# State-space loop: C and the state on partitions 32 to 63, and the read-out of the state issued directly behind the product of B and C

## The edit

B and C, which the convolution leaves on partitions 0 to 31 and 32 to 63 of one tile, are now written by one activation into one tile `bc` of 64 partitions; C is written a second time, to partitions 0 to 31, for the product of B and C. The state, the state's product in PSUM and the decay of a chunk lie on partitions 32 to 63. The read-out of chunk n-1 is taken out of `mix` and issued in `carried`, behind `scores` of chunk n and ahead of `tokens` of chunk n. It keeps its waits: for the state, and for the last y to have been read from PSUM. The number of instructions in a step is the same.

```diff
-        tot = keep.sb("decay_of_chunk", [S, NT, H])
+        tot = keep.sb("decay_of_chunk", [2 * S, NT, H])
...
-                nc.tensor.matmul(psT[:, 0:W], last_row[:, :], cp[:, :, :].rearrange("p t h -> p (t h)"),
+                nc.tensor.matmul(psT[S:2 * S, 0:W], last_row[:, :], cp[:, :, :].rearrange("p t h -> p (t h)"),
                                  start=True, stop=True).then_inc(s_tot, 1)
...
-            bT, cT = ([s.sb(f"{n}T{j}", [S, L]) for j in range(2)] for n in "bc")
+            bc = [s.sb(f"bcT{j}", [2 * S, L]) for j in range(2)]
+            cT = [s.sb(f"cT{j}", [S, L]) for j in range(2)]
...
-            state = s.sb("state", [S, HG, PD])
+            state = s.sb("state", [2 * S, HG, PD])
...
-                    nc.tensor.matmul(psZ[:, 0:P], bT[mm % 2][:, chunk], cT[mm % 2][:, chunk], start=True, stop=True)\
+                    nc.tensor.matmul(psZ[:, 0:P], bc[mm % 2][0:S, chunk], cT[mm % 2][:, chunk], start=True, stop=True)\
                         .then_inc(s_z, 1)
...
-                    nc.tensor.transpose(psX[:, GF:GF + S], bT[mm % 2][:, chunk], ident[0:S, 0:S]).then_inc(s_xt, 1)
+                    nc.tensor.transpose(psX[:, GF:GF + S], bc[mm % 2][0:S, chunk], ident[0:S, 0:S]).then_inc(s_xt, 1)
+
+                def carried(it, p):
+
+                    (slot, b, c), mm = steps[p], p // NC
+                    if c > 0:
+                        pe.wait_ge(s_ys, it * N + (p + 1))
+                        pe.wait_ge(s_S, it * NS + (st_at(p - 1) + 2))
+                        nc.tensor.matmul(psY[:, GF:2 * GF], bc[mm % 2][S:2 * S, c * P:(c + 1) * P],
+                                         state[S:2 * S, :, :].rearrange("s h d -> s (h d)"), start=True, stop=True)
 
                 def mix(it, p):
...
                     pe.wait_ge(s_ys, it * N + (p + 1))
-                    if c > 0:
-                        pe.wait_ge(s_S, it * NS + (st_at(p - 1) + 2))
-                        nc.tensor.matmul(psY[:, GF:2 * GF], cT[mm % 2][:, c * P:(c + 1) * P],
-                                         state[:, :, :].rearrange("s h d -> s (h d)"), start=True, stop=True)
...
-                        nc.tensor.matmul(psS[0:S, 0:GF], bt[j][:, :], xde[j][:, :, :].rearrange("p h d -> p (h d)"),
+                        nc.tensor.matmul(psS[S:2 * S, 0:GF], bt[j][:, :], xde[j][:, :, :].rearrange("p h d -> p (h d)"),
                                          start=True, stop=True).then_inc(s_st, 1)
...
                         scores(it, n)
+                    if there(it, n - 1):
+                        carried(it, n - 1)
+                    if there(it, n):
                         tokens(it, n)
...
-                        nc.scalar.activation(bT[mm % 2][:, :], acc[j][0:S, :], ACT.Silu)
+                        nc.scalar.activation(bc[mm % 2][:, :], acc[j][0:2 * S, :], ACT.Silu)
                         nc.scalar.activation(cT[mm % 2][:, :], acc[j][S:2 * S, :], ACT.Silu).then_inc(s_ft, 1)
```

More of the change, by code:

```diff
@@ L1830, in mamba @@
             psR = [s.ps(f"R{j}", (P, 1024), BF16) for j in range(2)]
-            psT = s.ps("T", (H, T))
+            psT = s.ps("T", (2 * S, T))
             block = s.block()
@@ L1845, in _ @@
                 for t in range(NT):
-                    last = nc.tensor.transpose(psT[:, t * P:(t + 1) * P], v[:, t, :], ident[:, :])
+                    last = nc.tensor.transpose(psT[0:H, t * P:(t + 1) * P], v[:, t, :], ident[:, :])
                 last.then_inc(s_aT, 1)
@@ L1920, in _ @@
                 dve.wait_ge(s_pool, 7)
-                aT3 = psT[:, :].rearrange("h (t p) -> h t p", p=P)
+                aT3 = psT[0:H, :].rearrange("h (t p) -> h t p", p=P)
                 chain(nc.vector.tensor_copy(start[:, :, 0:1], aT3[:, :, 0:1]))
@@ L1933, in _ @@
                 dve.wait_ge(s_tot, 1)
-                nc.vector.tensor_copy(tot[:, :, :], psT[:, 0:W].rearrange("p (t h) -> p t h", h=H))
+                nc.vector.tensor_copy(tot[S:2 * S, :, :], psT[S:2 * S, 0:W].rearrange("p (t h) -> p t h", h=H))
         with Stage(nc, name + "m") as s:
@@ L2329, in step @@
                         if c < NC - 1:
-                            ps3 = psS[0:S, 0:GF].rearrange("s (h d) -> s h d", h=HG)
+                            ps3 = psS[S:2 * S, 0:GF].rearrange("s (h d) -> s h d", h=HG)
                             dve.wait_ge(s_st, it * NS + (st_at(p) + 1))
                             if c == 0:
-                                nc.vector.tensor_copy(state[:, :, :], ps3).then_inc(s_S, 1)
+                                nc.vector.tensor_copy(state[S:2 * S, :, :], ps3).then_inc(s_S, 1)
                             else:
                                 nc.vector.tensor_tensor(
-                                    state[:, :, :], state[:, :, :],
-                                    tot[:, tt, heads].unsqueeze(2).to_broadcast([S, HG, PD]), ALU.mult)\
+                                    state[S:2 * S, :, :], state[S:2 * S, :, :],
+                                    tot[S:2 * S, tt, heads].unsqueeze(2).to_broadcast([S, HG, PD]), ALU.mult)\
                                     .then_inc(s_sc, 1)
                                 dve.wait_ge(s_sc, it * (2 * NB * (NC - 2)) + (p // NC * (NC - 2) + c))
-                                nc.vector.tensor_tensor(state[:, :, :], ps3, state[:, :, :], ALU.add).then_inc(s_S, 1)
+                                nc.vector.tensor_tensor(state[S:2 * S, :, :], ps3, state[S:2 * S, :, :], ALU.add).then_inc(s_S, 1)
                     if there(it, n - 3):
```

## What the kernel has to compute

```python
H, P, G, S = (32, 64, 8, 32)
zxbcdt = (hidden_states @ W_in + b_in) * mup_vector
z, xBC, dt = ...                     # split on the last axis
xBC = silu(causal_conv4(xBC) + conv_b)
x, Bm, Cm = ...                      # split; B and C are shared by the 4 heads of a group
dt = softplus(dt + dt_bias)
a  = exp(dt * -exp(A_log))
db = dt[..., None, None] * x[..., None] * Bh[:, :, :, None, :]
states = associative_scan(combine, (a, db), axis=1)[1]       # s_t = a_t * s_(t-1) + db_t
y = einsum('blhps,blhs->blhp', states, Ch) + D_param[None, None, :, None] * x
y = y * silu(z); y = y * rsqrt(mean(y * y per group) + EPS) * norm_w
return y @ W_out + b_out
```

## Baseline

| | before |
|---|---|
| median of the runs | 3192.48 us (3187.99 to 3197.71) |
| profiled execution | 3192.49 us, span 3190.7 us |
| mean granted clock of TensorE | 0.932 |
| TensorE busy, whole span | 2814.9 us (88%) |
| VectorE busy, whole span | 2049.8 us (64%) |
| stretch 640 to 1240 us (state-space loop): TensorE busy | 596.49 us of 600 |
| same stretch: VectorE, ScalarE, GpSimd busy | 552.40, 358.05, 444.78 us |
| same stretch: granted clock | 0.99 |
| read-out of the state (L2149), first and last start | 430.8 us, 1259.0 us |
| read-out: matmul records, median of one | 192, 478 ns |

### Its profile

How to read it: one execution, slowest core, us unless ns; L and a number is a source line. 1 busy time by engine, 2 the same in 40 slices (tenths; PEclk the granted TensorE clock), 3 DMA queues, 4 the chain that set the end, 5 groups by cost and what they waited for, 6 DMA issues and landing times. The chain is left out here.

```text
span 3190.7 us, 46617 instructions
## 1 busy us (share of the span) xinstructions
PE 2814.9 (88%) x14360; PEld 1965.5 (62%) x14360; DVE 2049.8 (64%) x3606; ACT 1365.6 (43%) x3250; POOL 1412.7 (44%) x1440
## 2 busy tenths in 40 slices
PE   5996299999999998699569999978889885999998
PEld 2664167767677776366348888854444443788887
DVE  5223679989899998422355555565887875455554
ACT  2221256655566665222132222236887874222222
POOL 3332556777677776133222121115777774121210
PEclk8998579999999998799789999979999996999999
DMA  6112100000000000511211010000000001110000
GB/s 222 44 44 76 14 17 10 14 14 1 14 14 14 14 1 10 193 42 44 77 34 42 15 30 0 1 15 1 1 1 0 0 1 38 31 30 15 15 0 27
DMA packets 113036, 93.55 MB, mean 29 GB/s; under 512 B 58589, under 2 KB 100094, under 8 KB 112838
## 3 DMA queue, kind: packets, MB, share of 16 engines
q1 hardware_dynamic: 101126, 68.29, 7.2%
q0 software_dynamic: 7488, 18.63, 1.8%
q10 hardware_dynamic: 4224, 4.19, 0.4%
HBM read 76.39 MB, written 16.53 MB: 29 GB/s over the span
## 5 line engine op out<-in xcount | busy, mean ns | idle before, releaser
L1407 POOL TENSOR_TENSOR atm_probs_lo<-atm_probs,atm_probs_hi 128x512 fp32r<-128x512 f32 x256 | 330.9, 1309 | 115.4 <-ACT atm_probs_hi L1527 114.2
L534 ACT ACTIVATE f_e_h_hi<-f_e_h 128x512 fp32r<-128x512 f32 x192 | 121.4, 632 | 528.4 <-DVE f_e_h L626 528.4
L496 POOL TENSOR_TENSOR f_e_g_hi<-f_e_raw_g,zero 128x768 fp32r<-128x768 f32 x16 | 24.0, 1499 | 630.2 <-PE f4x_O L76 268.6
L2045 POOL TENSOR_TENSOR ssmm_mix<-ssmm_decay,ssmm_cb 128x512 f32<-128x512 f32 x128 | 189.9, 1484 | 184.1 <-DVE ssmm_decay L2306 182.6
L633 DVE TENSOR_TENSOR f_e_h_lo<-f_e_h,f_e_h_hi 128x512 fp32r<-128x512 f32 x192 | 159.8, 832 | 161.9 <-ACT f_e_h_hi L534 161.9
L2283 DVE SCALAR_TENSOR_TENSOR ssmm_conv<-ssmm_padded,ssm_conv_w_x,ssmm_conv 128x512 f32<-128x512 f32 x198 | 211.3, 1067 | 47.4 <-ACT ssmm_conv L2215 45.1
L1573 DVE TENSOR_REDUCE atm_row_max<-atm_S 128x1 f32<-128x512 f32 x256 | 170.9, 673 | 43.5 <-PE atm_S L1448 43.1
L1526 ACT ACTIVATE atm_probs<-atm_T 128x512 f32<-128x512 f32 x256 | 153.1, 598 | 83.9 <-PE atm_T L1467 83.1
L2306 DVE TENSOR_TENSOR_SCAN ssmm_decay<-ssmm_ps_decay,ssm_delta 128x512 f32<-128x512 f32 x128 | 154.9, 1210 | 0.0
L1527 ACT ACTIVATE atm_probs_hi<-atm_T 128x512 fp32r<-128x512 f32 x256 | 153.3, 599 | 0.0
L2152 PEld LDWEIGHTS ssmm_ps_y<-ssmm_xdt,ssmm_mix 128*128 128x128 f32 x1024 | 127.5, 196 | 33.2 <-issue 33.1
(11 more groups left out here) (678 smaller groups left out, 9000.2 us busy)
## 6 DMA issues: line engine op xcount, KB each, us to landing
f_w_g<-in_L_ffn_w_dram SPq DMA_DIRECT2D x16, 512.0 KB, 9.1
f_w_u<-in_L_ffn_w_dram SPq DMA_DIRECT2D x16, 512.0 KB, 9.9
f_w_d<-in_L_ffn_w_dram SPq DMA_DIRECT2D x16, 512.0 KB, 10.4
f_e_raw_g<-in_L_ffn_wg_dram SPq DMA_DIRECT2D x32, 192.0 KB, 2.6
f_e_raw_u<-in_L_ffn_wu_dram SPq DMA_DIRECT2D x32, 192.0 KB, 3.6
f_e_raw_d<-in_L_ffn_wd_dram SPq DMA_DIRECT2D x16, 384.0 KB, 4.2
ssmn_back<-f_y_rows SPq DMA_DIRECT2D x8, 512.0 KB, 5.7
f4n_back<-f_y_rows SPq DMA_DIRECT2D x8, 512.0 KB, 6.9
```

What stands on the lines that cost most here:

```text
L1407: nc.gpsimd.tensor_tensor(pr[j][1][:, :], pT[j][:, :], pr[j][0][:, :], ALU.subtract)\
L2045: nc.gpsimd.tensor_tensor(mt[j][:, :, :], lt[j][:, :, :], cb[j][:, :].unsqueeze(1).to_broadcast([P, HG, P]), ALU.mult)\
```

## Measured

Change in run time: +1.4%.

The changed kernel takes 3239.73 us (median; 3239.08 to 3240.89), the kernel before 3193.99 us beside it: a ratio of 1.0145, 95% interval 1.0128 to 1.0163. It is slower by 46 us. The loop accounts for 40 of them: from the start of the first to the start of the last instruction on the tile of y in PSUM it lasts 838.1 us before and 878.5 us after. All else in the profiled executions is 2352.6 and 2358.6 us, and between 2348.8 and 2360.0 us in all kernels of this study, so a difference of a few us between two whole times can lie outside the loop.

The account below looks back on a forecast made before the run. TensorE sets the pace (busy 596.49 of 600 us); its saving of 38 to 58 us is capped by VectorE at 32 cycles x 1.0 to 1.3 us, 32 to 42 us, taken as 34. Forecast 3158 us, range 3140 to 3180.

Parts of the forecast that it names:

- TensorE's saving: Read-out moved behind the product of B and C: 0.4 to 0.6 us saved in 96 steps, 38 to 58 us.
- The step that failed: State-space loop: the change removes no work and only moves the read-out; no VectorE cost was counted for partitions 32 to 63.
- The room on VectorE: VectorE idles 1.31 us before one tap in four steps; this caps the gain at 1.0 to 1.3 us a cycle.
- The rival that was named: TensorE waits for the state at the earlier read-out: 0.3 us lost in 96 steps, 3221 us; slower 0.05.

Follow-up runs that it names:

- both cures: Changed kernel with VectorE's state operations over partitions 0 to 63 and GpSimd's chunk 3 mix waiting for VectorE's tap; 3206.78 us, ratio 1.0041.

## Afterwards

### Why the prediction was wrong

The forecast was a gain of 34 us; the kernel became 46 us slower. The main cause of the loss is the place of the state on partitions 32 to 63: with it VectorE's work for four steps went from 24.6 to 25.9 us, in a loop where VectorE had little time to give. About half of that is the starts of its operations on the state, and about half a convolution tap that now gives way to GpSimd. TensorE, which then stood and waited, ran at its lower clock behind the waits, and that added to the loss.

A cycle is four steps, read here from one copy of y at chunk 0 to the next on VectorE, 31 in the loop. The work is the cycle less the waits in it; low clock is what the granted clock shows at 1.2 GHz between 420 and 1250 us. All times are in us.

| kernel | over the kernel before beside it | profiled loop | work of VectorE in a cycle | VectorE's cycle where no low stretch falls in it (number) | low clock |
|---|---|---|---|---|---|
| before | 0 | 838.1 | 24.63 | 25.80 (28) | 27.3 |
| changed | +45.7 | 878.5 | 25.93 | 26.42 (10) | 133.1 |
| new order alone | -1.5 | 834.7 | 24.57 | 25.53 (21) | 61.4 |
| changed, state operations over partitions 0 to 63 | +24.0 | 860.4 | 25.27 | 25.97 (9) | 105.8 |
| changed, GpSimd waits for the tap | +35.0 | 866.3 | 25.32 | 25.94 (14) | 116.1 |
| changed, both cures | +16.7 | 849.0 | 24.72 | 25.78 (14) | 95.6 |

**TensorE's saving was read rightly.** The prediction took the read-out to cost 0.82 us in its old place and 0.2 to 0.45 us in the new one. It costs 0.22 us: it starts within 0.01 us of the product of B and C, and reads partitions 32 to 63 where that one reads 0 to 31. With both on partitions 0 to 31 they run one behind the other and the read-out costs 0.44 us. The Trainium skill says of tiles of the array in "TensorEngine Tiling (Array Packing)", section "Tiling Modes", that different tiles can work in parallel; the trace agrees.

**The step that failed: the move to partitions 32 to 63 was priced at nothing.** The prediction counted only where the read-out stands in TensorE's order and took VectorE's operations as unchanged. Their durations are (0.41 us); their starts are not. Entering and leaving the state each take some 0.11 us more (0.45 us from start to start in place of 0.34), on a copy or a pair of operations three times in four steps: 6 x 0.11 = 0.67 us a cycle, 21 us in 32 cycles. With the same operations spread over partitions 0 to 63, everything else left as changed, the starts were at 0.34 us and the kernel 22.4 us faster. With the new placement but the old order of TensorE the kernel took 3241.14 us, as with the whole change (3239.73); with the new order alone 3191.89 us, as before; and with B and C in one tile alone 3189.64 us. So the loss comes with the state's place, not with the tile nor the order. The Trainium skill has a rule for the starts in "VectorE: DVE Perf Modes", section "Two Vector instructions with no wait between them": an operation whose input or output starts in another group of 32 partitions than the last one's waits until every earlier operation has finished. By that rule the first of the state's operations and the one behind the last are held, and those from partition 0 are not; the trace agrees in both.

**A second cost came with the placement, and not through the starts.** At chunk 3 a convolution tap of VectorE meets GpSimd's mix product. Before, GpSimd gave way in 15 of 23 steps (mix 2.03 us, tap 0.73 us); with the state on partitions 32 to 63 VectorE always did (1.27 and 1.65 us), 0.63 us a cycle on the mean. It did so with the placement alone, and also with the state operations spread over partitions 0 to 63, where the starts were as before; it did not with the new order alone. The other taps together grew by some 0.35 us a cycle. The scaling of the state, in turn, meets GpSimd less and its step is 0.12 us shorter on the mean, twice a cycle. In sum, with what little else moved, that is the 1.3 us of the table, some 42 us in 32 cycles; the loop grew by 40.4 us, but the two need not agree, as VectorE's waits also change (below). With GpSimd made to wait for the tap the kernel was 14.7 us faster (11 us when set against the kernel before beside it), with both cures 33 us (29 us). The Trainium skill calls it a lock ("SBUF — State Buffer", section "SBUF: two separate sides"): VectorE with two inputs from SBUF and GpSimd exclude each other, and the one that starts first keeps the port. The lengths agree with a lock, since the longer operation has most or all of the other one's time in it. The order of the recorded starts doesn't agree: the mix starts some 0.16 us ahead of the tap in both kernels, whichever of the two gives way. Why the winner changed stays open.

**The room on VectorE was overrated.** The prediction saw 1.31 us of idle VectorE in a cycle and let TensorE's gain go up to that. With the new order alone, where VectorE's work is as before and TensorE saves 0.38 us a read-out, only 0.27 us a cycle came of it in cycles without a low clock (25.53 us in place of 25.80), and in all nothing. VectorE's waits did shrink in such cycles, from 1.29 us to 0.97 us there and to 0.83 us in the changed kernel, but in cycles with a low stretch they were 3.2 us and 2.1 us. So over 600 us the waits come to the same sum, 37.6 us before, 38.0 us after, 38.1 us with the new order alone: what VectorE no longer waits for at the full clock, it waits for at the low one. That VectorE mostly sets the length shows in the run without the state's scaling: it spares VectorE 64 x 0.46 = 29.4 us, and the kernel got 28.2 us faster, its profiled loop 19.9 us shorter.

**The clock was left out.** TensorE, ahead of VectorE, stands for the state or the gate, mostly 0.3 to 1.2 us at a time, and often runs at 1.2 GHz for some 3 to 10 us behind that: 133.1 us in the changed kernel, 27.3 us before. In the changed kernel 9 of TensorE's 10 cycles without a low stretch take 25.0 to 25.3 us, less than the 25.83 us of before; the other 21 bring the mean to 27.6 us. VectorE's cycles tell the size of it: at the full clock they are 0.62 us longer than before, some 20 us in 32 cycles, so about half of the loop's 40 us lies in the cycles with a low stretch. This is a reading of one trace and not an experiment. The experiment gives a lower bound: with matmuls that serve nothing in place of the waits the low clock fell to 37.5 us and the kernel was 12 us faster, in spite of 2.4 us more work in a cycle, which brought TensorE's own cycle to 26.3 us. The last 13 us, with both VectorE costs removed, lie in such cycles too: where the clock doesn't fall, VectorE's cycle is 25.78 us, as before, but it falls in 17 of 31 cycles where it fell in 3. That the waits and the clock are the cause there isn't shown by a run: with the waits filled as well the kernel took 3213.30 us, since the fillers brought TensorE's own cycle to 26.4 us, over the 25.83 us of before.

**The rival that was named** (TensorE stands for the state at the new place, 3221 us) did appear, 29 times and 24.1 us. It isn't what makes the 46 us: the same loss came with the read-out in its old place, where TensorE never stood for the state and stood for the gate instead, and with the new order alone TensorE stood for the state 20 times and 10.3 us with no loss in all.

### What to carry to other kernels

Before an engine's operands are moved to other partitions to help TensorE, look at all engines that touch them: on VectorE each change of the first partition between operations that could otherwise overlap cost 0.11 us here, and an operation over 64 partitions that begins at 0 took no longer than one over 32. Where two engines are within a few per cent of each other, the idle time of the second is not room until one knows what it waits for; take some of its work out and see whether the time follows. TensorE made faster stood more and ran longer at its low clock (61.4 us in place of 27.3 with the new order alone), and its saving of 0.38 us a read-out came to nothing. And a sum of waits over a long stretch can hide two kinds of cycles: split it by the granted clock.

### What the runs showed of the hardware

Two 32-partition matmuls, one on partitions 0 to 31 and one on 32 to 63, started within 0.01 us of each other; with both on 0 to 31 they ran one behind the other (0.63 and 0.85 us up to the next transposes). VectorE's fp32 operations of 128x256 follow each other at 0.34 us for 0.41 us of duration, and at 0.45 us where the first partition changes between 0 and 32. When a tap of VectorE met GpSimd's product, one took its own time (0.73 or 1.27 us) and the other its own and most or all of the first's (2.03 or 1.65 us). At chunk 3 GpSimd gave way in 15 of 23 steps of the kernel before and in none of 21 of the changed one. Waits of 0.3 to 1.2 us on TensorE were often followed by half-rate matmuls: the changed kernel, with 47 waits in the loop, ran 133.1 us at 1.2 GHz between 420 and 1250 us.
